# One more of seven operand low parts made by VectorE instead of GpSimd at each quarter boundary

**Profile.** The page is one execution under the profiler, slowest core; times in us unless marked ns, Lnnn a source line. Parts: engine busy times, 40 slices in busy tenths (PEclk is TensorE's granted clock), DMA queues, the critical chain, the costliest instruction groups (busy, mean ns, idle before and its releaser), DMA issues.

```text
span 1958.1 us, 33288 instructions
## 1 busy us (share of the span) xinstructions
PE 1878.2 (96%) x11664; PEld 1590.4 (81%) x11664; DVE 1532.0 (78%) x3325; ACT 965.7 (49%) x2252; POOL 696.8 (36%) x859
## 2 busy tenths in 40 slices
PE   6999999999999479999999999999999999999999
PEld 6899999999997358888877888886888887788887
DVE  5889888888888577777787777787777778777776
ACT  4777777777777343333334333443334334333332
POOL 3222122122221443344453333363334445333431
PEclk9999999999999799999999999999999999999999
DMA  7565565556545201211113211113121112311111
GB/s 216 129 146 132 138 147 129 142 144 145 128 116 160 97 22 65 87 65 54 44 67 116 76 54 65 59 39 120 64 86 65 55 46 73 109 54 54 54 44 43
DMA packets 148709, 178.60 MB, mean 91 GB/s; under 512 B 11200, under 2 KB 113600, under 8 KB 148544
## 3 DMA queue, kind: packets, MB, share of 16 engines
q1 hardware_dynamic: 148544, 176.48, 31.7%
HBM read 109.33 MB, written 16.78 MB: 64 GB/s over the span
## 4 chain that ended last, share of the span: by engine, by line
PE 79%; DVE 10%; issue 5%; POOL 3%; ACT 2%; SPq 1%; DMA 0%; POOLq 0%; DVEq 0%
PE gate_up L1474 29%; PE down L1530 18%; PE bank L629 17%; PE probs_t L756 4%; PE scores L730 3%; DVE ops_lo L970 2%; DVE acc L1331 2%; PE bank L619 1%; PE y L749 1%; POOL hidden L1133 1%; PE y L747 1%; PE down L1456 1%; DVE xo_lo L912 1%; PE down L1441 1%; PE y L748 1%
## 5 line engine op out<-in xcount | busy, mean ns | idle before, releaser
L1474 PE MATMUL gate_up<-xo_hi,ops_hi 128*128 128x512 f32 x1120 | 442.6, 395 | 29.7 <-DVE gated L1298 12.7
L1474 PE MATMUL gate_up<-xo_lo,ops_hi 128*128 128x512 f32 x1120 | 438.7, 392 | 0.0
L1474 PE MATMUL gate_up<-xo_hi,ops_lo 128*128 128x512 f32 x1120 | 438.6, 392 | 0.0
L1474 PEld LDWEIGHTS gate_up<-xo_hi,ops_hi 128*128 128x128 f32 x1120 | 211.2, 189 | 86.3 <-DVE gated L1298 18.9
L1331 DVE SCALAR_TENSOR_TENSOR acc<-down,scale,acc 128x512 f32<-128x512 f32 x320 | 238.4, 746 | 34.7 <-PE down L1530 34.3
L1530 PE MATMUL down<-d_hi,h_hi 128*128 128x512 f32 x640 | 249.0, 389 | 0.0
L1530 PE MATMUL down<-d_lo,h_hi 128*128 128x512 f32 x640 | 249.0, 389 | 0.0
L1530 PE MATMUL down<-d_hi,h_lo 128*128 128x512 f32 x640 | 249.0, 389 | 0.0
L1474 PEld LDWEIGHTS gate_up<-xo_lo,ops_hi 128*128 128x128 f32 x1120 | 211.7, 189 | 44.9
L1474 PEld LDWEIGHTS gate_up<-xo_hi,ops_lo 128*128 128x128 f32 x1120 | 211.7, 189 | 42.6
L1133 POOL TENSOR_TENSOR hidden<-hidden,gated 128x512 f32<-128x512 f32 x120 | 157.5, 1320 | 195.3 <-DVE hidden L1303 175.8
(11 more groups left out here) (169 smaller groups left out, 4572.0 us busy)
## 6 DMA issues: line engine op xcount, KB each, us to landing
g_raw<-in_w_gate SPq DMA_DIRECT2D x40, 512.0 KB, 3.8
u_raw<-in_w_up SPq DMA_DIRECT2D x40, 512.0 KB, 3.9
d_raw<-in_w_down SPq DMA_DIRECT2D x40, 512.0 KB, 3.7
k_stack<-k_hi SPq DMA_DIRECT2D x128, 128.0 KB, 2.6
q_stack<-q_hi SPq DMA_DIRECT2D x128, 128.0 KB, 2.6
c_in<-in_ctx_t SPq DMA_DIRECT2D x16, 512.0 KB, 3.8
x_in<-in_x SPq DMA_DIRECT2D x16, 512.0 KB, 3.8
k_stack<-k_lo SPq DMA_DIRECT2D x64, 128.0 KB, 2.6
```

The source lines that it names most:

```text
L1474: ins = pe.matmul(gu_ps[bank][:], ops[x][:, which, a, c, :], xo[y][:, b, c, :], start=(begins and c == 0 and i == 0), stop=(c == CH - 1 an ...
```

**Starting point.**

| What | Value |
|---|---|
| Median of 3 runs | 1960.84 us (1960.13 to 1962.72) |
| Profiled execution: time, span | 1959.79 us, 1958.1 us |
| TensorE matmuls busy | 1878.2 us (96%) |
| VectorE busy | 1532.0 us (78%) |
| ScalarE busy | 965.7 us (49%) |
| GpSimd busy | 696.8 us (36%) |
| Mean granted TensorE clock | 0.987 of full speed |

**Computes.**

```python
g = jnp.einsum('td,edf->etf', x, w_gate)
u = jnp.einsum('td,edf->etf', x, w_up)
f_all = jnp.einsum('etf,efd->ted', jax.nn.silu(g) * u, w_down)
picked = jnp.take_along_axis(f_all, topk_idx[:, :, None], axis=1)
y = jnp.sum(picked * topk_w[:, :, None], axis=1).reshape(B, S, D)
y = y + _glu_mlp(hidden_states, ws_gate, ws_up, ws_down)
...
x = x + jnp.tanh(g_ffn[0]) * y
```

**Modification.** The set of low parts assigned to GpSimd loses T1, and VectorE makes T1's low part, after B21's and before T3's. This holds for the first quarter and for the three later boundaries. T4 stays on GpSimd. The semaphore that each consumer waits on, and its count, follow from the same set.

```diff
-    ON_POOL = (T1, T4)
+    ON_POOL = (T4,)
...
         for t in range(TILES):
             rows(0, t)
-        for b in (B11, T2, B21, T3, B22):
+        for b in (B11, T2, B21, T1, T3, B22):
             x_lo(0, b)
...
             if early:
                 weights_lo(dve, up + 2, W_A)
             if prepares:
+                x_lo(n, T1)
                 x_lo(n, T3)
                 x_lo(n, B22)
             if m:
```

**Effect.** About level: a run takes 0.38% less time than it did.

| What | Before | After |
|---|---|---|
| Median | 1960.84 us (1960.13 to 1962.72), 5 runs | 1954.54 us (1951.99 to 1954.80), 5 runs |
| Ratio, 95% interval | | 0.9962 [0.9947, 0.9976] |
| Profiled execution: time, span | 1959.79, 1958.1 us | 1954.80, 1953.1 us |
| VectorE busy | 1532.0 us | 1528.0 us |
| GpSimd busy | 696.8 us | 682.9 us |

By the medians the kernel is 6.3 us (0.32%) faster; the ratio, taken over all the runs, says 0.38%, with an interval from 4.7 to 10.4 us. Timed again beside the kernel before on another occasion, the changed kernel took 1955.08 us against 1961.35 us, 6.3 us less, ratio 0.9966 [0.9953, 0.9978].

The account below looks back on a forecast made before the run. TensorE was taken to bound the kernel, idling 2.25 us before P3 at each boundary. Four times 1.0 us of earlier sums plus 3.6 us of clock gave 7.6 us: 1953.2 us, range 1951.3 to 1958.5.

Parts of the forecast that it names:

- Taking turns: At quarter boundaries, one GpSimd hold removed saves VectorE about 2.2 us; its own added operation costs 1.1 to 1.2 us.
- The pause: TensorE's wait before P3 at each later boundary: third sum about 1.0 us sooner, new pause about 1.2 us.
- The clock: P3 and P4 behind the pause: no clock fall, somewhat likelier than not, 1.2 us at each of three boundaries.
- The first quarter: In the first quarter, one low part taking turns with GpSimd becomes a plain 1.2 us operation, worth about 1.0 us.
- The slower end: T4 delayed, VectorE loses as many turns; four additions of 1.2 us, about 1965.6 us; slower by over 0.2%: chance 0.05.

**Why the prediction was right, with one term too large.**

The prediction was 1953.2 us; measured were 1954.54 us, 6.3 us less than before where 7.6 us had been forecast: 1.0 us at the start and, at each of three boundaries, 1.0 us of pause and 1.2 us of clock.

The main cause: at each of three quarter boundaries, taking one subtraction off GpSimd let VectorE finish earlier the sum that product P3 waits for. TensorE's pause before P3 went from 2.25 to 1.28 us, and behind the shorter pause TensorE's clock no longer fell. One boundary went from 22.03 to 19.85 us in the traces, 0.97 us by the pause and 1.2 us by the clock, 6.45 us over the three. With the pause lengthened again to 2.7 us by two extra VectorE operations, T1 still on VectorE, the clock fell at all three boundaries and the kernel took 1963.28 us, none of the gain left. The pause part moved as expected in every run that changed it. The clock part is what the profiles show, six falls at six boundaries before and none at six after; why a given pause brings a fall stays open.

- **Taking turns.** The prediction said that a 128x1024 subtraction on GpSimd keeps VectorE's subtractions waiting for about 2.2 us, and that the same work costs VectorE 1.1 to 1.2 us. With GpSimd doing T4 twice in the changed kernel, each boundary grew by 2.20 to 2.24 us, and the kernel took 1963.63 us. With T1's low part left out at the boundaries, each took 18.71 us, 1.14 us less than in the changed kernel. Both prices held. The Trainium skill, page "SBUF — State Buffer", section "SBUF: two separate sides", says that the port pair shared by VectorE and GpSimd is an exclusive lock, taken by a VectorE operation with two SBUF inputs against a GpSimd operation that reads SBUF. The traces agree: VectorE's T1 took 2.90 us beside GpSimd's T4 and 1.21 us alone, while the addition that reads PSUM took 0.74 us beside GpSimd.
- **The pause.** Forecast 1.0 us shorter at each boundary, measured 0.94 to 0.97 us. Right.
- **The clock.** Forecast, as somewhat likelier than not, that the clock would not fall behind a pause of some 1.2 us, worth 1.2 us at each boundary. From P3 to the logits it took 4.5 us before and 3.3 us after. Right in size and in outcome, in both profiles of each kernel. The prediction's 2.7 us for P3 and P4 at full speed, itself only an estimate, came to 3.3 us in the trace with the wait before P4 for VectorE's sum, and that wait is what the prediction had held back when it credited 1.2 us and not 1.8. The reason given, that the length of the pause decides, was too simple. With T4 made twice on GpSimd, pauses of 2.53 and 2.54 us brought no fall; with T1 moved in the first quarter only, pauses of 2.18 and 2.23 us brought none either. No row of the kernel before could decide it, and the prediction put its chance at little more than even: that it came out was in part luck.
- **The first quarter.** Forecast 1.0 us, measured 0.5 us, the term that was mis-sized. The step took GpSimd to be out of the way once T4 was made. By the trace it went straight on to the next stage's weight sums, and a 128x256 addition took one more turn while VectorE made T3 and B22. With T1 moved in the first quarter only, the restart at P3 came 20.2 instead of 20.7 us after the first low part began; the kernel took 1961.31 us against 1962.27 us, a difference within the noise.
- **The slower end.** It supposed that VectorE would lose as many turns as before and pay 1.2 us more. The four low parts of VectorE at a boundary show it did not: `h_lo` went from 2.90 to 0.68 us, T3 with B22 from 3.90 to 2.35 us, and only the added T1 waited, some 1.7 us for GpSimd's T4.

The account does not close to the last microsecond. The mended terms, 6.45 us at the boundaries and 0.5 us at the start, give 7.0 us, and the medians show 6.3 us, though the interval of 4.7 to 10.4 us holds both. In the first pair of profiles, the part from the first low part of the expert half to the end went from 1279.9 to 1272.1 us, 7.8 us, but that part began at 681.0 us in the changed kernel and at 678.2 us in the one before. In the second pair it went from 1279.1 to 1272.2 us, 6.9 us, and began at 681.2 and 680.0 us. This beginning lay between 678.2 and 681.5 us over all eight profiles (two of each kernel and one of each of four variants), and at 681.5 us in the variant without T1's low part, whose attention half and first quarter are those of the kernel before. So whether the later beginning has to do with the change or is scatter is open. It is also open how often the clock falls in the timed executions that were not profiled.

**What to carry to other kernels.**

Price work on GpSimd not by its own length but by what it takes from VectorE: here a GpSimd subtraction off the critical path cost TensorE 2.2 us through VectorE's waiting, and the same work on VectorE 1.14 us, though VectorE is the busier engine. Check what the freed engine starts next, since it may take the turn that was gained. And where TensorE pauses for about 2 us, look at the granted clock behind the pause: here a fall cost 1.2 us at a boundary, as much again as the 0.97 us of pause that was removed. Do not count on it either way before a second profile.

**What the hardware showed that I had not expected.**

The fall of the clock does not follow from the length of the last pause alone. In eight profiles with three boundaries each, it fell behind none of the nine pauses of 1.31 us or less (six in two profiles of the changed kernel, three with T1 left out). Of nine pauses of 2.18 to 2.25 us, seven were followed by a fall; the two without one, 2.18 and 2.23 us, were in one execution, and another execution had falls after 2.19 us. All three of 2.71 to 2.73 us were followed by a fall. None of three of 2.53 or 2.54 us was, although a pause of 0.70 us had gone before. The first quarter shows the same. There the kernel before paused for 2.79 us ahead of P3 without a fall, in its first profile: the granted clock from 698.90 to 704 us was 1.00, and the matmuls start 0.23 us apart.

```profile
698.90 0.50 PE L1474 MATMUL gate_up<-xo_hi,ops_hi 128*128 128x512 f32 x1 [2.79 <-DVE gated L1298]
```

And a pause of 1.80 to 1.82 us in the next stage, which all eight profiles have at 723 to 726 us, brought a fall in three of them (granted clock 0.66, 0.73 and 0.72 from 725 to 730 us) and none in five. One of the three is the second profile of the kernel before, whose first profile had none there. So one unchanged kernel can have the fall or not behind the same pause. What else decides, such as where in time the pause lies, wasn't tried. The Trainium skill, page "TensorE: Matmul & The Clock Gate", section "What's actually happening", says that the clock is gated by how busy TensorE has been lately, between 1.2 and 2.4 GHz, and that the number of slow matmuls in one kernel varies from run to run. The two levels agree with the traces, where matmuls in a fall start 0.43 us apart and others 0.23 us apart, and the slow matmuls began anywhere from 0.36 us after the restart at P3 (second profile of the kernel before, first boundary) to 2.42 us (first profile, second boundary). What sets this no run here isolates. TensorE's timeline in a fall, in the changed kernel with the pause lengthened:

```profile
1646.43 0.63 PE L1480 MATMUL gate_up<-xo_hi,ops_hi 128*128 128x512 f32 x1
1646.86 0.63 PE L1480 MATMUL gate_up<-xo_hi,ops_lo 128*128 128x512 f32 x1
```
